# Decoder block: where the rows for the expert routing are normalised and stored, and when expert weights are split

## The diff under test

- The rows of the first group (tiles 0 to 15) are normalised during the second group's convolution: GpSimd works out `all_rstd` and minus mean times rstd ahead of the second group's heads, ScalarE normalises one tile per head in place in `x_res` (16 activations, heads 10 to 25), and four stores of four tiles on SyncE's queue write them to `xn_rows`. In the routing, batches 0 to 3 are transposed straight from `x_res`, and only batches 4 to 7 go through `xn_c` and are stored there.
- The router weights are loaded at the start of the second group of the convolution, not at the start of the routing.
- ScalarE splits the high part of expert b in batch b+1 after its third tile (before: expert b at the end of batch b+2), VectorE the low part of expert b right after routing batch b (before: after batch b+1). Only the last expert's split is left behind the last batch.
- VectorE's statistics of the second group's rows come first in the routing, ahead of them no rows are normalised; GpSimd's rstd of them is formed ahead of its first scatter.

```diff
--- before.py
+++ after.py
@@ -80,6 +80,8 @@
         passed = sem("passed")
         ident = sbuf("ident", [P, P])
+        w_router = sbuf("w_router", [P, EC, NE])
+        router_load = sem("router_load")
         all_stats = sbuf("all_stats", [P, NT, 6])
         all_moments = sbuf("all_moments", [P, NT, 2])
@@ -1026,12 +1028,18 @@
             x2_rstd_step = sem("x2_rstd_step")
             x2_rstd = sem("x2_rstd")
             x2_stored = sem("x2_stored")
+            x2_normal = sem("x2_normal")
+            x2_rows_stored = sem("x2_rows_stored")
             w_down_load = sem("w_down_load")
             Y_START, PRODS_START, XT_START, X2_START = TAP_BUFS, 2, 2, 8
             Z_START, XT_DONE_START, HALVED_START = 2, 2, 2
             QUADS = SH // PAIR_BUFS
+            X2_FIRST_HEAD = 10
+            X2_STORE_TILES = 4
+            X2_ROW_STORES = GT // X2_STORE_TILES
+            xn_tiles = xn_rows.rearrange("(t p) e -> p t e", p=P)
             Z_ORDER = list(range(0, GT, 2)) + list(range(1, GT, 2))
@@ -1080,6 +1088,7 @@
                 for g in range(2):
                     if g:
+                        sp.dma_start(w_router[:], router_t.rearrange("(c p) n -> p c n", p=P)).then_inc(router_load, 16)
                         sp.wait_ge(pairs_ready, SH)
                         sp.dma_start(ctx_g[:], ctx_view[:, :, GB * T:]).then_inc(ctx_load, 16)
                     for k in range(SH // TAP_BUFS):
@@ -1088,6 +1097,12 @@
                             sp.wait_ge(y_ready, k * TAP_BUFS + (g * SH + r + 1 - TAP_BUFS + Y_START))
                             sp.dma_start(taps[r][:], skewed[ds(k * TAP_BUFS + r, 1), :, :].rearrange("o p c -> p (o c)"))\
                                 .then_inc(tap_load[r], 16)
+                        if g and k >= QUADS - X2_ROW_STORES:
+
+                            first = (k - (QUADS - X2_ROW_STORES)) * X2_STORE_TILES
+                            sp.wait_ge(x2_normal, first + X2_STORE_TILES)
+                            sp.dma_start(xn_tiles[:, first:first + X2_STORE_TILES, :],
+                                         x_res[:, first:first + X2_STORE_TILES, :]).then_inc(x2_rows_stored, 16)
             @block.gpsimd
             def _(pool):
@@ -1129,12 +1144,18 @@
                         reciprocal_sqrt(pool, all_rstd[:, GT:NT], all_moments[:, GT:NT, 1], var_eps[:, GT:NT],
                                         newton[:, GT:NT], c_rstd_step, 0, c_rstd, passed)
+                    else:
+
+                        pool.wait_ge(x2_moments, GT)
+                        reciprocal_sqrt(pool, all_rstd[:, 0:GT], all_moments[:, 0:GT, 1], var_eps[:, 0:GT],
+                                        newton[:, 0:GT], x2_rstd_step, 0, x2_rstd, passed)
+                        wait_apart(pool, x2_rstd, 1, passed)
+                        pool.tensor_tensor(newton[:, 0:GT], all_moments[:, 0:GT, 0], all_rstd[:, 0:GT], ALU.mult)\
+                            .then_inc(x2_rstd, 1)
+                        wait_apart(pool, x2_rstd, 2, passed)
+                        pool.tensor_scalar(newton[:, 0:GT], newton[:, 0:GT], -1.0, None, ALU.mult).then_inc(x2_rstd, 1)
                     quads(pool, lambda k, r: head_step(g, k, r))
                     fold(g, QUADS - 1, PAIR_BUFS - 1)
-
-                pool.wait_ge(x2_moments, GT)
-                reciprocal_sqrt(pool, all_rstd[:, 0:GT], all_moments[:, 0:GT, 1], var_eps[:, 0:GT],
-                                newton[:, 0:GT], x2_rstd_step, 0, x2_rstd, passed)
             @block.tensor
             def _(pe):
@@ -1219,11 +1240,22 @@
                     act.wait_ge(prods_ready, k * PAIR_BUFS + (r + g * SH + 1 - 2 + PRODS_START))
                     ring_of(q_ring[r % 2], q_g, k * PAIR_BUFS + r).then_inc(q_ring_ready, 1)
+                def normalise_x2(t):
+
+                    if t == 0:
+                        act.wait_ge(x2_rstd, 3)
+                        act.wait_ge(x2_stored, 16)
+                    act.activation(x_res[:, t, :], x_res[:, t, :], ACT.Identity, bias=newton[:, t:t + 1],
+                                   scale=all_rstd[:, t:t + 1]).then_inc(x2_normal, 1)
+
                 def head_step(g, k, r):
                     if not (is_int(k, QUADS - 1) and r + 1 >= PAIR_BUFS):
                         turn_q(g, *head_at(k, r, 1))
                     if not (is_int(k, QUADS - 1) and r + PAIRS_AHEAD >= PAIR_BUFS):
                         turn_ctx(g, *head_at(k, r, PAIRS_AHEAD))
+                    t = k * PAIR_BUFS + r - X2_FIRST_HEAD
+                    if g and 0 <= t < GT:
+                        normalise_x2(t)
                 for g in range(2):
                     act.wait_ge(ctx_load, 16 * g + 16)
@@ -1341,6 +1373,8 @@
         ROW_BUFS = 6
         AHEAD = 5
         ROUTE_OPS = 24
+        N_ROUND = GT // (2 * BATCH)
+        SPLIT_AFTER = 2
         LAST_ROUND = RING - 1
@@ -1353,7 +1387,6 @@
             w_gu_lo = sb("w_gu_lo", [P, NE, EC, 2 * FI], F32R)
             w_gu = (w_gu_hi, w_gu_lo)
-            w_router = sb("w_router", [P, EC, NE])
             tile_expert_i = sb("tile_expert_i", [P, N_TILES], I32)
             tile_row_i = sb("tile_row_i", [P, N_TILES], I32)
             tile_wait_i = sb("tile_wait_i", [P, N_TILES], I32)
@@ -1423,7 +1456,6 @@
             ps_logit = [ps_gu[:, i, :] for i in range(2)]
             ps_rank = ps_ht
-            router_load = sem("router_load")
             w_half_load = [sem(f"w_half_load{i}") for i in range(2)]
             w_gu_hi_ready = sem("w_gu_hi_ready")
             w_gu_ready = [sem(f"w_gu_ready{i}") for i in range(2)]
@@ -1551,10 +1583,10 @@
             def _(sp):
                 for e in (NE - 2, NE - 1):
                     sp.dma_start(w_down[:, e, :, :], down[e].rearrange("(c p) n -> p c n", p=P)).then_inc(w_down_load, 16)
-                sp.dma_start(w_router[:], router_t.rearrange("(c p) n -> p c n", p=P)).then_inc(router_load, 16)
                 for e in range(NE):
-                    sp.wait_ge(n_ready, e * BATCH + 1)
+                    if e > NE // 2:
+                        sp.wait_ge(n_ready, (e - NE // 2) * BATCH + 1)
                     for half in range(2):
                         if e:
@@ -1572,7 +1604,7 @@
                     sp.wait_ge(pairs_scattered[par], ROUNDS * BATCH * TOP * 16)
                 for par in range(2):
-                    sp.wait_ge(n_stored[par], ROUNDS * BATCH * 16)
+                    sp.wait_ge(n_stored[par], (ROUNDS - N_ROUND) * BATCH * 16)
                 def load_pairs(kk, r, last):
                     n = tile_no(kk, r)
@@ -1611,11 +1643,11 @@
                 pool.affine_select(out=before_b[:], in_=ones_b[:], compare_op=ALU.is_gt, fill=0.0, base=0,
                                    pattern=[[1, P]], channel_multiplier=-1).then_inc(m_consts, 1)
-                pool.wait_ge(m_moments, GT)
-                reciprocal_sqrt(pool, all_rstd[:, GT:NT], all_moments[:, GT:NT, 1], var_eps[:, GT:NT], newton[:, GT:NT],
-                                m_rstd_step, 0, m_rstd, passed)
-
                 def scatter_pairs(k, par, last):
+                    if first_round(k) and par == 0:
+                        pool.wait_ge(m_moments, GT)
+                        reciprocal_sqrt(pool, all_rstd[:, GT:NT], all_moments[:, GT:NT, 1], var_eps[:, GT:NT],
+                                        newton[:, GT:NT], m_rstd_step, 0, m_rstd, passed)
                     wait_apart(pool, pair_rows_ready, batch_no(k, par) + 1, passed)
                     for i in range(BATCH):
                         for s in range(TOP):
@@ -1663,7 +1695,8 @@
                 pool.wait_ge(tiles_known, 1)
                 for par in range(2):
-                    pool.wait_ge(n_stored[par], ROUNDS * BATCH * 16)
+                    pool.wait_ge(n_stored[par], (ROUNDS - N_ROUND) * BATCH * 16)
+                pool.wait_ge(x2_rows_stored, X2_ROW_STORES * 16)
                 for r in range(AHEAD):
                     gather(0, r)
                 pool.wait_ge(x2_stored, X2_STORES * 16)
@@ -1675,12 +1708,13 @@
                 def n_transposes(k, par, i):
                     t = batch_no(k, par) * BATCH + i
-                    pe.wait_ge(n_ready, t + 1)
+                    if t >= GT:
+                        pe.wait_ge(n_ready, t - GT + 1)
                     pe.wait_ge(nt_kept, t + 1 - 2 + NT_START)
+                    rows = xn_c[par * BATCH + i][:] if t >= GT else x_res[:, t, :]
                     for c in range(EC):
-                        last = pe.transpose(ps_x[:, i % 2, c * P:c * P + P], xn_c[par * BATCH + i][:, c * P:c * P + P],
-                                            ident[:])
+                        last = pe.transpose(ps_x[:, i % 2, c * P:c * P + P], rows[:, c * P:c * P + P], ident[:])
                     last.then_inc(nt_done, 1)
                 def logits(k, par, i):
@@ -1799,6 +1833,8 @@
                     act.wait_ge(x2_stored, stored_by(e))
+                    if e < NE // 2:
```

(38 more changed lines are left out.)

## The computation

```
x = x + attention(layernorm(x))             # 16 x 256 tokens, 512 wide, 16 heads, ALiBi
x = x + conv(ctx, ctx, layernorm(x))        # per head: outer products of ctx, long causal
                                            # convolution with ssm_kernel, times the query
x = x + moe(layernorm(x))                   # ffn below

def moe(hs):                                # hs: 4096 tokens x 512
    probs = softmax(hs @ router_gate.T)     # 8 experts
    scores, idx = top_k(probs, 2); scores /= scores.sum(-1)
    # tokens sorted by expert; per expert e:
    inter = hs[tokens_of_e] @ gate_up[e]    # 512 -> 2 x 256
    h = up * silu(gate)
    out[tokens_of_e] += (h @ down[e]) * score
```

## Where the time went without the edit

| | before |
|---|---|
| median of three runs | 1561.42 us (1557.85 to 1562.09) |
| profiled execution, its own time | 1557.24 us |
| span of its trace | 1555.5 us |
| busy: PE, DVE, ACT, POOL | 92%, 72%, 55%, 41% of the span |
| slices 28 to 31 of 40 (38.9 us each), PE clock granted | tenths 9, 5, 5, 5 |
| the same slices, PE busy | tenths 9, 8, 8, 2 |

### One profiled run, no edit

The page is one execution under the profiler, slowest core; times in us unless marked ns, Lnnn a source line. Parts: engine busy times, 40 slices in busy tenths (PEclk is TensorE's granted clock), DMA queues, the critical chain, the costliest instruction groups (busy, mean ns, idle before and its releaser), DMA issues. The chain is left out here.

```text
span 1555.5 us, 30810 instructions
## 1 busy us (share of the span) xinstructions
PE 1437.6 (92%) x8785; PEld 1204.2 (77%) x8785; DVE 1124.3 (72%) x3220; ACT 852.9 (55%) x2149; POOL 643.3 (41%) x831
## 2 busy tenths in 40 slices
PE   5899999999999999968999799996882999999997
PEld 5788888888888888756777677776881888888885
DVE  5788888888888887755888888888664555555553
ACT  3877777777877777743222322220331555555554
POOL 2011111111111111125888468873665455555553
PEclk9999999999999999979999999997555999999999
DMA  7544344343444443636221341113783465566663
GB/s 201 126 108 107 97 107 102 100 104 98 105 104 109 110 110 93 203 147 221 56 55 49 136 149 55 55 42 122 179 217 96 78 114 104 103 107 108 110 110 52
DMA packets 89429, 172.89 MB, mean 111 GB/s; under 512 B 26032, under 2 KB 26032, under 8 KB 88240
## 3 DMA queue, kind: packets, MB, share of 16 engines
q1 hardware_dynamic: 59696, 115.12, 27.5%
q0 software_dynamic: 17952, 35.54, 12.9%
q10 hardware_dynamic: 11616, 20.27, 4.5%
HBM read 77.84 MB, written 44.53 MB: 79 GB/s over the span
## 5 line engine op out<-in xcount | busy, mean ns | idle before, releaser
L1165 PE MATMUL ps_y<-pairs,taps 128*128 128x288 f32 x1280 | 313.2, 408 | 7.8 <-DVE prods L1299 5.6
L1165 PEld LDWEIGHTS ps_y<-pairs,taps 128*128 128x128 f32 x1280 | 243.6, 191 | 77.0 <-issue 7.3
L871 ACT ACTIVATE probs<-neg_scores,neg_max 128x256 f32<-128x256 f32 x512 | 255.4, 505 | 22.3 <-DVE neg_max L675 22.1
L675 DVE CUSTOM_DVE_ANT_0 neg_scores<-ps_scores,alibi 128x256 f32<-128x256 f32 x512 | 194.7, 417 | 77.8 <-PE ps_scores L538 60.2
L2072 DVE TENSOR_TENSOR down_lo<-w_down,down_hi 128x1024 fp32r<-128x1024 f32 x71 | 87.1, 1226 | 130.9 <-ACT down_hi L1856 130.9
L1658 POOL DMA_INDIRECT out<-y_row,back x71 | 111.8, 1575 | 150.2 <-DMA out<-y_row,back 103.5
L881 ACT ACTIVATE probs_t<-ps_probs_t 128x512 f32<-128x512 f32 x208 | 124.1, 597 | 86.7 <-PE ps_probs_t L549 86.6
L549 PE MATMUL ps_probs_t<-ident,probs 128*128 128x128 f32 x1024 | 155.0, 274 | 5.6 <-ACT probs L871 5.5
L1204 ACT ACTIVATE q_ring<-q_g 128x512 f32<-128x512 f32 x64 | 40.2, 630 | 218.4 <-DVE ps_y L1292 206.4
L419 POOL COPY inv_wide<-inv_sum 128x512 f32<-128x512 f32 x32 | 18.8, 615 | 310.0 <-DVE inv_sum L691 310.0
L549 PEld LDWEIGHTS ps_probs_t<-ident,probs 128*128 128x128 f32 x1024 | 122.0, 141 | 17.3 <-ACT probs L871 7.4
(11 more groups left out here) (206 smaller groups left out, 3698.7 us busy)
## 6 DMA issues: line engine op xcount, KB each, us to landing
q_stack<-q_hi SPq DMA_DIRECT2D x128, 128.0 KB, 2.3
k_stack<-k_hi SPq DMA_DIRECT2D x128, 128.0 KB, 2.3
taps<-kernel_pad SPq DMA_DIRECT2D x64, 256.0 KB, 3.0
x_in<-in_x SPq DMA_DIRECT2D x16, 512.0 KB, 3.6
q_stack<-q_lo SPq DMA_DIRECT2D x64, 128.0 KB, 2.3
k_stack<-k_lo SPq DMA_DIRECT2D x64, 128.0 KB, 2.3
x_rows<-x_mid SPq DMA_DIRECT2D x16, 512.0 KB, 3.1
ctx_g<-in_ctx_t SPq DMA_DIRECT2D x2, 4096.0 KB, 13.2
```

The lines of the kernel that those rows point to most:

```text
L675: last = dve.tensor_tensor_reduce(neg_scores[h % 2][:, tt, :], ps_scores[h % 2][:, tt, :], alibi[h % 2][:, P - P * tt:P - P * tt + T], -Q_ ...
L871: last = act.activation(probs[h % 2][:, tt, :], neg_scores[h % 2][:, tt, :], ACT.Exp, bias=neg_max[par][:, h, tt:tt + 1], scale=-1.0, accu ...
L1165: last = pe.matmul(ps_y[par][:, lc, :].rearrange("p (b q) -> p b q", b=GB)[:, :, 0:PAIRS], taps[r][:, block_cols:block_cols + P], pairs[r] ...
```

## Forecast, written ahead of the run

GpSimd's pair scatters were taken to set the routing's end. An earlier start (6.2 us) and fewer waits (6 us) summed to -12, against allowances of +1 and +1: 1551.5 us predicted, range 1545 to 1557.

## Timing with the edit

The kernel needs nearly the same time, 0.32% less.

The changed kernel takes 1556.88 us (median of 20 runs, 1552.92 to 1560.04), against 1561.53 us for the kernel before in 20 runs: the ratio is 0.9968, with a 95% interval of 0.9959 to 0.9976. That is 5.0 us faster (3.7 to 6.4); 10 us were forecast. The profiled execution has a span of 1553.5 us.

What follows compares the result with a forecast made beforehand.

Steps and rivals of the forecast that it cites:

- That the scatters set the end: Routing: GpSimd's 64 pair scatters, running almost without a pause from 1093.41 to 1187.09 us, set its end; TensorE follows.
- The start: Routing's start: first transposes 4.0 us sooner, four row normalisations (2.2 us) gone, so scatters begin 6.2 us sooner.
- The waits: Routing: half the row stores leave, and with them some 6 of GpSimd's 7.5 us of waiting for VectorE.
- The allowances of +1 each: Losses: +1 us for GpSimd's rstd chain at the convolution groups' border, +1 us for earlier splits shortening weight loads' slack.
- The strongest way to end slower: Routing: eight batches each wait some 3 us for weights split sooner, +24 against -12, giving 1573 us; slower: chance 0.04.

## Review

### Why the prediction was half right

**The main cause of the measured 5 us is the earlier start of the scatters.** In all four kernels that carry the whole change's start, the first scatter comes 20.63 to 20.64 us after the block of the routing begins, against 25.65 us in the kernel before: 5.0 us, as much as the median fell (4.65 us between the medians, 5.0 by the ratio of 0.9968). With the router weights alone loaded earlier, which is a part of this start, the first scatter came 2.2 us sooner, and the time fell by about as much (ratio 0.9988, 0.9976 to 1.0001). Everything behind the first scatter gave nothing in sum: in the profiled executions the scatters' stretch even grew, from 93.7 to 96.1 us, and stretches of single executions vary by some 4 us.

**That the scatters set the end: right.** The prediction held that GpSimd's 64 pair scatters pace the routing and that TensorE, at a granted clock of 0.5 (the lower of its two levels, 1.2 GHz), follows. Where little else disturbs them, with the four 1 MB stores of the residual to the output taken out of the routing, they run through in 87.5 us with 2.3 us of waiting, and that kernel takes 0.9927 of the time before. From the end of the last scatter to the end of the trace all kernels run here need nearly the same, 366.3 to 370.2 us. The clock stayed at 0.50 from 1068 to 1189 us in the changed kernel too, as assumed; TensorE idled 5.60 us ahead of the first batch instead of 10.17. (On the page of the kernel before, slice 28 of 40, about 1050 to 1089 us, reads 7 tenths of clock and 6 tenths of PE busy, and not 9 and 9 as its table has it: the clock falls within this slice, and is 0.50 from 1068 us on.)

**The start: mechanism right, size 6.2 us predicted, 5.0 us measured.** TensorE's first transposes were to come 4.0 us sooner, behind GpSimd's last constant; counted from the start of the routing they came 4.5 us sooner (1.90 us behind it instead of 6.42). Then 2.2 us were to go with four row normalisations on VectorE between the first logits and the first scatter. They brought 0.5 us: from the first maximum of the logits to the converted destinations VectorE took 6.8 us before and 6.4 us after. The normalisations, 0.55 us each, had stood between small instructions that wait for one another, and in large part in their gaps: without them that piece of the chain (the second pass from `is_best` to `chosen_b`) takes 1.34 us instead of 2.25, which is 0.9 us and not 2.2. Of the 0.9 us another 0.45 went to a wait for TensorE's ranks (`place<-ps_ht`), which was not there before. Two parts of the change are needed for the 5.0 us: with the router weights alone loaded earlier the first scatter gains only 2.2 us (it comes at 23.42 us), because VectorE, with eight rows still ahead of its statistics, then sets it. The other part, without the earlier load, was not run by itself.

**The waits: the step that failed.** The prediction counted 6 us from GpSimd's waits for VectorE, since half of the row stores leave the routing. VectorE's wait for these stores did fall, from 7.6 to 4.0 us, but GpSimd waited 7.5 us before and 8.6 us after; nothing came of the 6 us. The step took the row stores as the cause because VectorE's waits name them. The transfers are late because of the four 1 MB stores of the residual to the output in the same stretch: with these stores out of the routing, GpSimd's wait falls to 2.3 us in the changed kernel, and to 1.6 us in the kernel before, which still has all 32 row stores. The longest landing of a half of weights falls from 11.5 us (before) and 13.15 us (a load on the changed kernel's chain) to 6.6 and 6.9 us, and that of a row store from 10.5 and 14.3 us to 8.5 and 8.7 us. The Trainium skill, in "DMA: Bandwidth & Descriptors", section "Issuing engines are not separate DMA queues", says that DMAs issued by different engines run on the same 16 DMA engines and interleave; the traces agree, since the loads on SyncE's queue and the row stores on ScalarE's were late together and recovered together. The loads stand in the same queue of SyncE as the output stores; whether they lose more by standing there or by sharing the engines was not separated.

**The delay moves from wait to wait.** In the changed kernel the weights land late, ScalarE is held at its split, the row stores behind it go out late, and VectorE waits 4.0 us for them. With further row buffers this wait is gone, and GpSimd still waits 5.4 us, now through a late split of weights; with the splits put back late, 6.8 us. Their ratios, 0.9974 (0.9962 to 0.9987) and 0.9973 (0.9963 to 0.9983), are those of the change itself.

**The allowances of +1 each: not seen.** GpSimd's chain for the rstd, now at the border of the convolution's groups, cost nothing visible: from the store of the first group's residual at that border to the start of the routing it is 173.8 us in the changed kernel (894.18 to 1068.01) and 173.9 us before (893.91 to 1067.76). The splits one batch sooner, alone in the kernel before, measured 1.0005 (0.9995 to 1.0015). The strongest way to end slower, 3 us of waiting for weights in each of eight batches, did not come about. The prediction read ScalarE's 7.7 us of waiting for weights as slack already used up, but 7.2 of them belong to the last expert, behind the last batch. For the first seven experts the wait rose from 0.5 to 9.3 us, and that did not lengthen the time: with the splits put back late it is 6.2 us at the same ratio. The two allowances made up by luck for 2 of the 7.2 us by which the start and the waits fell short of their forecast.

**What stays open.** In the kernel before, taking the output stores out removed 5.9 us of GpSimd's waiting and 4.7 us of the scatters' stretch, but only 2.4 us of time (0.3 to 4.2). One profile was taken of it, and its routing began 2.0 us later than before. The store that was moved into the convolution is not the reason: the store ahead of it already went out 1.9 us later (895.79 against 893.91), and from there to the routing both profiles need 173.9 us. Why the median fell by less than the stretch was not found. Nor is it settled what the change is worth without these stores: by the ratios of the two kernels that lack them, 0.9927 and 0.9985, about 9 us (6 to 12 with their intervals combined, an estimate from two sessions), of which the earlier start is 5.1 us and the shorter stretch 1.5 us.

### What to carry to other kernels

A wait that names a DMA tells which transfer came last, not why it was late: before counting a wait as gained, list what else moves in that stretch, and keep the wait in the sum if the large transfers stay. A sum of waits must also be split by place: 7.2 of the 7.7 us that ScalarE waited for weights stood behind the last batch, where no scatter waited for them. Work taken out of a dependent chain of small instructions is worth its time only if it did not stand in the chain's gaps; here 2.2 us of it were worth 0.9 in the chain and 0.5 at its end. If an engine paces a stretch almost without a pause, the sure gain is its earlier start, and the start has to be followed on every engine that feeds it: the 16 KB load alone gave 2.2 of the 5.0 us.

### What the runs showed of the hardware

The slowest half of weights (512 KB) landed in 6.6 and 6.9 us in the two kernels without 1 MB stores in the routing, and in 11.3 to 13.8 us in the six with them (for the changed kernel, 13.15 us, a load on its chain); the waits that follow move from one engine to another when single waits are removed, with the time unchanged. Most scatters of 128 pairs (48 to 53 of the 64) occupy GpSimd for 0.97 us, with 0.30 us between two, but three to seven of the 64 take 1.5 to 2.0 us, in every kernel run here; why was not looked into.
